# First expert stage: shared blocks first for all tokens in plain fp32, another routing chain, weights spread in pairs of 32-row groups

### Which function is being tuned?

```python
# E, K, H = 64, 8, 32 routed experts, top 8, hidden 32;  ES, HS = 2, 256 shared
probs = softmax(xf @ router_w + router_b)
tw, ti = top_k(probs, 8); tw = tw / tw.sum(-1)
for e in range(64):
    cw = where(ti == e, tw, 0).sum(-1)
    routed += cw[:, None] * (silu(xf @ W1[e] + B1[e]) @ W2[e] + B2[e])
shared = sum(silu(xf @ sw1[s] + sb1[s]) @ sw2[s] + sb2[s] for s in range(2))
x = layernorm(x + routed + shared)
```

### Which lines change?

The shared blocks of all four chunks now run ahead of every routed block, in plain fp32 on the unsplit weights and activations, one matmul each for the hidden and the output product; their sum and the shared biases are added to X by VectorE once a chunk. The router bias is added by a second matmul with a row of ones instead of by VectorE, the maximum is taken out of the top 8 that VectorE finds in the logits ahead of the exponential, and the eight values alone are summed. The weights stand in 32-row groups, high and low halves of 16 experts each; a spread is a matmul over 32 rows, and the spreads of two steps are issued together after the second hidden product of the pair. The routed blocks run in an order in which the two of a pair lie in different groups. All low halves in the routed steps are made by VectorE; GpSimd splits weights and activations only.

```diff
--- before.py
+++ after.py
@@ -81,9 +81,9 @@
         d = p % HD
         rope[n, 0] = cos[d // 2]
         rope[n, 1] = sin[d // 2] * np.where(d % 2 == 0, -1.0, 1.0)[:, None]
-    sel1 = np.zeros((2, E1, KB1, 128), np.float32)
-    for kb in range(KB1):
-        sel1[:, 4 * kb + p // 32, kb, p] = 1.0
+    sel1 = np.zeros((4, 2, 4, 4, 4, 128), np.float32)
+    for kb in range(4):
+        sel1[:, :, kb, p // 32, kb, p] = 1.0
     ids = np.zeros((128, I_N), np.float32)
     ids[:, I_TOK:I_TOK + NT] = p[:, None] + 128 * np.arange(NT)
     ids[:, I_SLICE:I_SLICE + NSL] = np.arange(NSL)
@@ -96,7 +96,7 @@
     kept = rope[:, :, :32].reshape(2, 2, 32, 2, CH)
     kept = np.concatenate([kept[:, :, :, n % 2] for n in range(NCH)], 2)
     rope = np.concatenate([rope, kept], 3).transpose(0, 2, 1, 3)
-    return {"consts": c, "rope": rope, "sel1": sel1.reshape(128, -1),
+    return {"consts": c, "rope": rope, "sel1": sel1.reshape(128, 512),
             "ids": ids, "empty": empty, "first": first}
@@ -137,7 +137,9 @@
     a["m1_b1"] = np.concatenate([x["L0_ffn_b1"].reshape(KB1, 128), x["L0_ffn_sb1"].reshape(KBS, 128)]).T
     w2 = np.concatenate([x["L0_ffn_w2"].reshape(KB1, 128, DM), x["L0_ffn_sw2"].reshape(KBS, 128, DM)])
     a["m1_w2"] = w2.transpose(1, 0, 2).reshape(128, -1)
-    a["m1_b2"] = np.concatenate([x["L0_ffn_b2"], x["L0_ffn_sb2"]])
+    b2 = x["L0_ffn_b2"].reshape(4, 1, E1 // 4, DM)
+    a["m1_b2"] = np.broadcast_to(b2, (4, 2, E1 // 4, DM)).reshape(128, DM)
+    a["m1_sb2"] = x["L0_ffn_sb2"].T
     swap = np.arange(128) ^ 1
     a["norm_w"] = np.stack([x["L1_attn_norm1_w"], x["L1_attn_norm2_w"]], 1)
     for n in "gl":
@@ -192,6 +194,7 @@
         ssm_bias = sb("ssm_bias", [128, MH])
         norm_w = sb("half_norm_w", [128, 2])[:, :]
         w_out = sb("w_out", [128, MH * 128])
+        sb2_sum = sb("sb2_sum", [128, 1])
         ident_b, band_b = (sb(n, [128, 128], bf16) for n in ("ident_b", "band_b"))
@@ -729,38 +732,43 @@
                 dve.tensor_tensor(X[:, tok(c)], X[:, tok(c)], bank[4 + c][:, :], ADD).then_inc(resid_ready, 1)
-        logits = place(0, NT, E1)
-        kept = place(1024, NT, E1)
-        cw2 = place(2048, NT, 2, E1)
-        best = place(4096, NT, 8)
-        rowv = place(4224, 3, NT)
-        cwt = place(4352, T)
+        logits_all = place(0, NT * (E1 + 8))
+        logits = logits_all[:, 0:NT * E1].rearrange("p (t e) -> p t e", t=NT)
+        top = logits_all[:, NT * E1:].rearrange("p (t e) -> p t e", t=NT)
+        kept = place(1152, NT, E1)
+        cw2 = place_half(2176, NT, 4, 2, E1 // 4)
+        best = place(4224, NT, 8)
+        rowv = place(4352, 2, NT)
         cw_halves = place_half(6400, T)
         hid = [place(8448 + CH * n, CH) for n in range(3)]
         hidw = [place(9984 + CH * n, CH) for n in range(3)]
         W0 = MH * T * 3 + 512
         NB1 = KB1 + KBS
         m1_w2 = place(W0, NB1, 128)
-        sel1_f = place(W0 + 128 * NB1, KB1, 128)
-        W0 += 128 * (NB1 + KB1)
-        sel1 = place_half(W0, KB1, 128)
-        W0 += 128 * KB1
+        w2_low = place_half(W0, NB1, 128)
+        W0 += 128 * NB1
+        sel1_f = place(W0, 4, 128)
+        sel1 = place_half(W0 + 512, 4, 128)
+        W0 += 1024
         w1_halves = [place_half(W0 + 128 * NB1 * n, NB1, 128) for n in range(2)]
         W0 += 128 * NB1 * 2
-        w2_halves = [place_half(W0, NB1, 128), place_half(W0 - 128 * (NB1 * 3 + KB1 * 2), NB1, 128)]
+        w2_halves = [place_half(W0, NB1, 128), w2_low]
         W0 += 128 * NB1
-        x_halves = [[place_half(W0 + CH * (2 * n + a), CH) for a in range(2)] for n in range(2)]
-        h_halves = [[place_half(W0 + 2048 + CH * (2 * n + a), CH) for a in range(2)] for n in range(3)]
+        x_halves = [[place_half(W0 + CH * (2 * n + a), CH) for a in range(2)] for n in range(NCH)]
+        W0 += 2 * CH * NCH
+        h_halves = [[place_half(W0 + CH * (2 * n + a), CH) for a in range(2)] for n in range(3)]
         m1_w1, m1_b1 = wts["m1_w1"], wts["m1_b1"]
-        shared, routed = list(range(KB1, NB1)), list(range(KB1))
-
-        steps1 = [(c, kb) for c in (0, 1) for kb in shared] + [(c, kb) for c in (0, 1) for kb in routed]
-        steps1 += [(c, kb) for c in (2, 3) for kb in shared + routed]
-        before = [sum(kb < KB1 for c, kb in steps1[:n]) for n in range(len(steps1) + 1)]
-        FIRST1, POOL1 = 2 * KBS, 6
-        first_of = [steps1.index((c, KB1)) for c in range(NCH)]
-        last_of = [max(n for n, s in enumerate(steps1) if s[0] == c) for c in range(NCH)]
-        w_groups = [KB1] + list(range(0, KB1, 4))
+        w1_plain = m1_w1[:, :].rearrange("p (a b) -> p a b", b=128)
+        shared = list(range(KB1, NB1))
+        routed = [8 * a + 4 * g + k for a in range(2) for k in range(4) for g in range(2)]
+
+        dense1 = [(c, kb) for c in range(NCH) for kb in shared]
+        steps1 = [(c, kb) for c in range(NCH) for kb in routed]
+        dense_bank = (3, 4, 7, 3)
+        spread_bank = (4, 5, 3)
+        first_of = [KB1 * c for c in range(NCH)]
+        last_of = [KB1 * c + KB1 - 1 for c in range(NCH)]
+        w_groups = list(range(0, KB1, 4))
         w_split, x_split, high_done, split_done = (
             sem(n) for n in ("w_split", "x_split", "hidden_high", "hidden_split"))
         route_ready, cw_ready, cwt_ready, cwt_split = (
@@ -768,7 +776,9 @@
         soft_in, soft_out = sem("soft_in"), sem("soft_out")
         up_ready, silu_done, spread_ready, scaled, m1_out, sel_cast = (
             sem(n) for n in ("up_ready", "silu_done", "spread_ready", "scaled", "m1_out", "sel_cast"))
-        late_in = sem("late_in")
+        dense_up, dense_silu, dense_down, dense_added = (
+            sem(n) for n in ("dense_up", "dense_silu", "dense_down", "dense_added"))
+        late_in, down_done = sem("late_in"), sem("down_done")
         def sp_moe1(sp):
             names = [n for n in wts]
@@ -780,64 +790,101 @@
         def pe_moe1(pe):
             pe.wait_ge(m1_in, 16 * len(wts))
-            for t in range(NT):
-                pe.wait_ge(normed, t // 4 + 1)
-                ins = pe.matmul(bank[t // 8][:, 64 * (t % 8):64 * (t % 8) + 64], X[:, 128 * t:128 * t + 128],
-                                wts["r1_w"][:, :], start=True, stop=True)
-                if t % 8 == 7:
-                    ins.then_inc(route_ready, 1)
+
+            def logit(h):
+
+                for t in range(8 * h, 8 * h + 8):
+                    pe.wait_ge(normed, max(2, t // 4 + 1))
+                    o = bank[5 + h][:, 64 * (t % 8):64 * (t % 8) + 64]
+                    pe.matmul(o, X[:, 128 * t:128 * t + 128], wts["r1_w"][:, :], start=True, stop=False)
+                    ins = pe.matmul(o, wts["ids"][0:1, I_ONE:I_ONE + 128], wts["r1_b"][0:1, :], start=False, stop=True)
+                ins.then_inc(route_ready, 1)
+
+            def dense_in(n):
+                c, kb = dense1[n]
+                pe.wait_ge(normed, c + 1)
+                if n >= 3:
+                    pe.wait_ge(dense_silu, n - 2)
+                pe.matmul(bank[n % 3][:, :], w1_plain[:, kb], X[:, tok(c)], start=True, stop=True).then_inc(dense_up, 1)
+
+            def dense_out(n):
+                c, kb = dense1[n]
+                if n == 0:
+                    pe.wait_ge(late_in, 32)
+                if kb == KB1 and c == 2:
+                    pe.wait_ge(normed, NCH)
+                if kb == KB1 and c == 3:
+                    pe.wait_ge(dense_added, 1)
+                pe.wait_ge(dense_silu, n + 1)
+                pe.matmul(bank[dense_bank[c]][:, :], m1_w2[:, kb], hid[n % 3], start=(kb == KB1), stop=(kb == NB1 - 1))\
+                    .then_inc(dense_down, 1)
             def turn(g):
                 if g == 0:
                     pe.wait_ge(cw_ready, 1)
+                    pe.wait_ge(dense_added, 2)
                 if g >= 2:
                     pe.wait_ge(cwt_split, g - 1)
                 for t in range(4 * g, 4 * g + 4):
-                    ins = pe.transpose(bank[3 + g % 2][:, 128 * (t % 4):128 * (t % 4) + 128],
-                                       cw2[:, t].rearrange("p a e -> p (a e)"), const(K_ID, 128))
+                    ins = pe.transpose(bank[4 + g % 2][:, 128 * (t % 4):128 * (t % 4) + 128],
+                                       cw2[:, t].bitcast(f32).rearrange("p g a e -> p (g a e)"), const(K_ID, 128))
                 ins.then_inc(cwt_ready, 1)
             def up(n):
                 c, kb = steps1[n]
-                if n == POOL1 + 1:
-                    turn(0)
-                    turn(1)
                 if n < 3:
-                    pe.wait_ge(soft_in, 1)
-                if n >= 3:
+                    pe.wait_ge(dense_silu, len(dense1) - 2 + n)
+                else:
                     pe.wait_ge(silu_done, n - 2)
                 pe.wait_ge(x_split, c + 1)
                 pe.wait_ge(w_split, 2 * w_groups.index(kb // 4 * 4) + 1)
-                product(pe, bank[n % 3][:, :], [w[:, kb] for w in w1_halves], x_halves[c % 2], True, True)\
```

(189 more changed lines are left out.)

### What did one profiled run look like?

How to read it: one execution, slowest core, us unless ns; L and a number is a source line. 1 busy time by engine, 2 the same in 40 slices (tenths; PEclk the granted TensorE clock), 3 DMA queues, 4 the chain that set the end, 5 groups by cost and what they waited for, 6 DMA issues and landing times.

```text
span 821.3 us, 12080 instructions
## 1 busy us (share of the span) xinstructions
PE 621.0 (76%) x4620; PEld 350.7 (43%) x4620; DVE 522.7 (64%) x968; ACT 414.3 (50%) x576; POOL 157.6 (19%) x147
## 2 busy tenths in 40 slices
PE   3936995865999999695899989934779947038991
PEld 1423774454787877222222222201423315037770
DVE  7999999589687767668453455135834566104775
ACT  2361110343577776735899989933546615103330
POOL 5710010339001000303000000002210000542654
PEclk9977997958899999867799999976979977559996
DMA  5004300200000000604610000000264100161530
GB/s 180 0 1 58 105 4 3 116 0 1 0 1 2 1 0 1 250 1 153 204 54 1 14 23 17 1 26 0 77 209 125 54 26 0 58 200 53 178 110 32
DMA packets 32425, 48.01 MB, mean 58 GB/s; under 512 B 13479, under 2 KB 18537, under 8 KB 31561
## 3 DMA queue, kind: packets, MB, share of 16 engines
q1 hardware_dynamic: 28737, 36.35, 14.0%
q0 software_dynamic: 3632, 10.90, 4.0%
HBM read 34.70 MB, written 10.34 MB: 55 GB/s over the span
## 4 chain that ended last, share of the span: by engine, by line
PE 47%; DVE 29%; ACT 7%; issue 7%; DMA 4%; POOL 3%; SPq 3%; POOLq 0%; ACTq 0%; DVEq 0%
PE banks L1312 7%; PE banks L1293 6%; PE banks L237 4%; ACT work L1345 4%; PE banks L238 4%; PE banks L239 4%; PE banks L1475 4%; DVE work L309 3%; PE banks L1485 3%; PE banks L1289 2%; DVE work L308 2%; PE banks L822 2%; POOL x_sorted L1564 2%; SPq L1094 1%; PE banks L279 1%
## 5 line engine op out<-in xcount | busy, mean ns | idle before, releaser
L1345 ACT ACTIVATE work<-banks 128x1024 f32<-128x1024 f32 (+2 forms) x192 | 173.4, 952 | 35.7 <-PE banks L1293 34.4
L1293 PE MATMUL banks<-half 32*128 32x512 f32 (+2 forms) x384 | 89.5, 490 | 14.6 <-POOL half L1038 6.7
L1312 PE MATMUL banks<-work,arena 128*32 128x512 f32 (+2 forms) x768 | 97.2, 579 | 2.6 <-DVE work L1382 2.1
L1293 PEld LDWEIGHTS banks<-half 32*128 32x128 f32 x384 | 35.7, 186 | 110.9 <-ACT work L1345 83.5
L1382 DVE TENSOR_TENSOR work<-work,cst 128x1024 f32<-128x1024 f32 x32 | 38.2, 1223 | 65.5 <-ACT work L1345 65.5
L899 ACT ACTIVATE arena<-banks,w_m_b 128x512 f32<-128x512 f32 x80 | 55.2, 690 | 44.9 <-PE banks L239 44.9
L237 PE MATMUL banks<-half 128*128 128x512 f32 x160 | 67.3, 421 | 4.0 <-ACT half L903 2.0
L238 PE MATMUL banks<-half 128*128 128x512 f32 x160 | 65.0, 406 | 0.0
L239 PE MATMUL banks<-half 128*128 128x512 f32 x160 | 64.8, 405 | 0.0
L960 DVE TENSOR_TENSOR arena<-arena,banks 128x512 f32<-128x512 f32 x64 | 44.0, 688 | 25.7 <-ACT arena L899 24.3
L883 DVE TENSOR_TENSOR half<-arena,half 128x512 fp32r<-128x512 f32 x74 | 52.8, 719 | 3.6 <-ACT half L909 2.2
(11 more groups left out here) (265 smaller groups left out, 1225.7 us busy)
## 6 DMA issues: line engine op xcount, KB each, us to landing
half<-q_parts SPq DMA_DIRECT2D x32, 256.0 KB, 3.9
q_parts<-half SPq DMA_DIRECT2D x16, 256.0 KB, 4.0
arena<-arena SPq DMA_DIRECT2D x64, 64.0 KB, 2.1
arena<-in_rope SPq DMA_DIRECT2D x2, 1536.0 KB, 8.5
half<-k_parts SPq DMA_DIRECT2D x16, 128.0 KB, 3.0
x_sorted<-in_empty SPq DMA_DIRECT2D x1, 1950.0 KB, 14.3
arena<-x_sorted SPq DMA_DIRECT2D x15, 130.0 KB, 3.8
w_m_w<-in_m_w SPq DMA_DIRECT2D x1, 1280.0 KB
```

Source lines behind the costliest of these rows:

```text
L1293: ins = pe.matmul(bank[kv][:, 0:4 * w].rearrange("p (h q) -> p h q", h=4), k_rows[n][r, b, k0:k0 + 128], q_rows[r, b, :, q0:q0 + w], start ...
L1312: ins = pe.matmul(bank[4 + o % 2][32 * kv:32 * kv + 32, 0:4 * w], vt[n][:, tile, kv, :], p[:, kv % 2 * CH:kv % 2 * CH + 4 * w], start=(kt ...
L1345: act.activation(p, two[hp][:, :, 0:4 * w], ACT.Exp, scale=HD ** -0.5).then_inc(exp_done, 1)
```

### How fast was the old version?

| | before |
|---|---|
| time, median of 3 runs | 821.27 us (820.28 to 823.19) |
| profiled execution, its own time and its span | 823.19 us, 821.3 us |
| PE busy | 621.0 us (76%) |
| DVE busy | 522.7 us (64%) |
| ACT busy | 414.3 us (50%) |
| POOL busy | 157.6 us (19%) |
| chain that ended last | PE 47%, DVE 29%, ACT 7%, issue 7%, DMA 4% |
| L237, L238, L239 (`product`) | 67.3, 65.0, 64.8 us busy, 160 each |

### Did it help?

Slower: a run takes 0.86% more time than it did.

The changed kernel takes 827.91 us (median of 7 runs, 825.0 to 830.66) against 821.01 for the kernel before (7 runs beside it, 820.28 to 823.19): a ratio of 1.0086, 95% interval 1.0068 to 1.0104. It is slower, by 0.9%. Its profiled execution took 825.27 us with a span of 823.4, the second shortest of the seven; that of the kernel before, 823.19 us, was the longest of its seven.

What follows compares the result with a forecast made beforehand. TensorE was to set the pace after the first spread, with a loop through VectorE lengthening the routed steps. Head 11.6 - shared blocks 12 - slow start 3 + routed steps 5 = +1.6, so 823.0 us, range 812 to 831.

Steps and rivals of the forecast that it cites:

- The loop: Routed steps: spread, VectorE multiply and subtract, then output product take about 3.3 us a pair, 1.65 a step.
- the pair's own time: Routed steps: running two spreads at once doesn't shorten the steps; the attention's row-group pairs take about 0.43 each anyway.
- The head: Work ahead of the first spread: alone it ends at 213, with stalls and slow clock at 217.5, so 11.6 us later.
- the logits: Ahead of the first spread: twice the logit records, at 1.99 for eight, add 15.9 us.
- The shared blocks of the last two chunks: Stretch behind the first spread: these blocks leave it, saving about 12 us.
- the slow-clock stretch and the restart at its beginning: Start of the routed stretch: spread and first routed products ran at 0.43 each; some 3 us go.
- the routed steps: The 64 routed steps: each 0.08 us longer through the loop, 5 us more in all.
- The other way that the prediction named: Pair takes one product's time, VectorE keeps ahead at 1.47 a step, head without stalls: 811 us; no separate chance given.
- stalls and slow clock in the head: Ahead of the first spread: stalls and slow-clock stretches move its estimated end from 213 to 217.5.

### Why the direction was right and the size wrong

**Main cause.** The routed steps became slower: 1.78 us instead of 1.57, 13.9 us over 64 steps, which is more than the 9.3 that the rest of the change won between the two profiles (12.2 and 4.4 behind the first spread, less 7.3 ahead of it). Two parts of the change do it, about equally, and both come from how the matmuls that spread the tokens' weights were regrouped: in pairs behind a later product, and over 32 rows instead of 128. Put back to full 128-row spreads that each stand behind their own hidden product, with all the rest of the change kept, a step takes 1.59 and the kernel 818.99 us, 0.47% under the 821.94 of the kernel before timed beside it (ratio 0.9953, 0.9923 to 0.9982).

**The loop, forecast at 1.65 us a step.** With the two spreads behind the second hidden product, VectorE can multiply only after them, makes the low half of the step before after that, and the output product waits for it. Pairs of full-row spreads, which have the loop alone, take 1.69 a step, 0.10 more than full-row spreads each behind its own hidden product (1.59). The forecast had its mechanism and nearly its size (0.08 over the old pace). The other way about, with pairs over 32 rows, making the low half ahead of the waiting multiplication brought 1.78 down to 1.70.

**The change of row grouping, left out.** The prediction set the pair's own time, read as 0.43 from the attention's matmuls on two row groups, against two full spreads of 0.225 and put the difference at nothing. That is the step that failed: it looked at the pair and not at its neighbours. A matmul over 32 rows among matmuls over 128 starts 0.32 instead of 0.23 behind the last one, keeps the next product waiting until 0.43 behind it, and the matmul after that until 0.33. Lone 32-row spreads, which visit the other grouping twice as often, took 2.01 a step and 842.08 us. Together the pair and its edges take about 0.09 + 0.43 + 0.10 = 0.62, where two full spreads took 0.45: 0.17, and 0.22 a pair by the difference between the kernel with VectorE reordered (1.70, row change without loop) and the one with neither (1.59). Over 32 pairs that is 5 to 7 us. With the loop's 0.20 a pair it makes 0.42, against 0.39 between the changed kernel and the one with neither. The attention wasn't a measure of the pair either: there the second of two pairs starts 0.41 behind the first because it waits for ScalarE, as the row of its weight load says:

```profile
407.15 0.18 PEld L1293 LDWEIGHTS banks<-half 32*128 32x128 f32 x2 [0.23 <-ACT work L1345]
```

**Why the 0.43 isn't the matmul's.** Issued twice in a row, a second pair adds 0.24 to the 0.43 (it starts 0.34 behind the first, and the product 0.33 behind it), and so does a second lone spread. Two row groups do run at once at full pace; the other 0.19 of the 0.43 is paid once per visit to 32-row matmuls. In the trace the weight load of the spread starts with the spread itself (293.73 and 293.74), 0.31 behind the last product's start, where the load of an ordinary product starts 0.23 ahead of it (293.19 and 293.42). The product behind the pair shows the same: its load and itself both start at 294.16. It isn't the semaphores: pairs over all 128 rows stand in the same place behind the same waits, and the first one's load starts 0.23 ahead (291.74 and 291.97). A load that can no longer hide is so a likely reason. That TensorE first finishes what runs before it changes the grouping, and the load waits for that, would look the same; no run tells the two apart. The Trainium skill ("TensorE: Matmul & The Clock Gate", the table of "Why this matters for your kernels") says that a matmul of 32 rows takes as long as one of 128 and that the gain lies in running several at once: the 0.24 that a further one adds agrees, the 0.43 between 128-row matmuls doesn't. Its Part 3 says that weight loads overlap running matmuls only where the row group differs. The late load at the change would agree with that; but ordinary products, all on the same 128 rows, load 0.23 ahead while the matmul before runs, so the sentence doesn't hold for them and doesn't settle the cause.

**The head, forecast as 11.6 us later.** The first spread came 7.3 later in the profile of the changed kernel. The term was too large mostly by the logits: with their bias records they took 11.9 us (from 169.0 and from 179.9) where 15.9 was put down. The price, 1.99 for eight records, had been read where the granted clock was 0.50 (1.2 GHz); most of the logits now ran at 2.4 GHz. Windows of those eight records before, and of both halves after (length, busy by engine with records, clock, DMA):

```profile
173.34:175.33 1.99, 1.97 (x8) 1.78 (x8) 0.55 (x1) 0.00 (x0) 0.00 (x0) 0.50 0.00 0
```

```profile
169.03:174.73 5.70, 5.70 (x34) 4.61 (x32) 4.74 (x6) 0.72 (x2) 4.31 (x5) 0.99 0.00 0
179.91:186.12 6.21, 6.21 (x34) 5.02 (x32) 0.00 (x0) 0.69 (x1) 3.91 (x5) 0.90 0.00 0
```

In the six other builds with the same head the first spread stood 58.4 to 61.8 us behind the start of the stage's first layer norm, against 58.2 in that profile and 51.1 before. The short heads (58.2 to 58.9) show a mean granted clock of 0.74 to 0.84 from 10 to 30 us behind that start, the three long ones (61.1 to 61.8) 0.66 to 0.68, with the same TensorE instructions. Where the head is long, the first spread is 10 to 10.7 later than before, so 11.6 was nearer than the one trace shows.

**What was to be gained.** The shared blocks of the last two chunks, forecast at 12 us, did leave the stretch behind the first spread: before, chunk 2 with them took 32.0 us from bias product to bias product and chunk 1 without them 25.9, so 6.1 a chunk. From the first spread to the last bias product that stretch shrank by 2.7 only (121.17 to 118.48): 13.9 of loss against 12.2 for those blocks and, by difference, 4.4 for the slow-clock stretch and the restart at its beginning, forecast at 3. The routing on VectorE indeed left the chain. But plain fp32 costs TensorE 0.86 a product where three split ones cost 0.675, and TensorE, not VectorE, now sets the head's time.

**The sum.** +1.6 was forecast, 823.0 us in a range of 812 to 831; 827.91 was measured, +6.9. Between the two profiles the terms are +7.3 for the head (11.6 forecast), -12.2 for the shared blocks (-12), -4.4 for the slow start (-3) and +13.9 for the routed steps (+5): +4.6 in all. The stage of the two profiled executions, from its first layer norm's product to that behind it, differs by 4.4 (172.96 and 177.34). So the routed steps were 9 us too cheap in the forecast, 5 to 7 of them the price of the row change, and the head, 4 too dear in this trace, covered about half of that. With the head as traced and its other terms as they stand, the forecast would have read -2.7, faster: that it named the right direction, at a chance of 0.42, is in part luck. Where the rest of the median's 6.9 lies isn't shown; executions with the longer head would fit, but the changed kernel's one trace has the short one. The other way that the prediction named, 811 us with 1.47 a step and a head without stalls, doesn't add up by its own terms: the shorter steps alone make 811.5, and without the 4.5 us put down for stalls and slow clock in the head it would be about 807.

### What carries over to other kernels?

Before matmuls are packed into row groups, count the changes between groupings, not only the matmuls: here one visit to 32-row matmuls cost 0.38 us at its two edges beside the 0.24 that each pair takes. One pair so loses against two full matmuls (0.62 to 0.45), and only from two pairs on in one visit would it break even, by an estimate from the same distances (0.67 + 0.19 = 0.86 to 0.90). When an instruction is moved behind a later one of the same engine, follow the loop that it closes through the other engines and compare its length with the pace; and where the waiting engine has other ready work, put that first. A change of several parts can hold a gain: taken apart, this one is worth about 0.5% without the regrouped spreads, and lost more than that in them.

### What did the runs show of the hardware?

An engine can be shown busy from end to end and still lose an eighth of its pace: TensorE was busy for 29.40 of 29.40 us after and 25.86 of 25.92 before, for the same 16 steps, both at a granted clock of 1.00. The records of the matmuls at the edges are longer (0.50 instead of 0.39), and the loss shows in the distance of starts, and in the weight loads, which were busy for 18.64 us of that stretch after and 20.70 before. A 32-row spread that stands alone between 128-row matmuls costs as much as a pair on two row groups (0.43 to the next start in both), and one more in the same visit adds 0.24.
